# A graph kernel in fp32: all copies of x2 rows into the wide gather table move into the edge weight pass

### What is the reference?

```python
x = _layernorm(x + _L0_gnn_ref(...))                    # x1
x = _layernorm(x + _L1_gnn_ref(x, edge_index, W, b))    # x2
x = _layernorm(x + _L2_gnn_ref(x, edge_index, ...))     # x3
x = _layernorm(x + _L3_gnn_ref(x, ...))

def _L1_gnn_ref(x, edge_index, W, b):
    agg = segment_sum(x[src], dst)
    return relu((x + agg) @ W + b)

def _L2_gnn_ref(x, edge_index, ...):
    h = gelu(concatenate([x[row], x[col]]) @ mlp_w1 + mlp_b1)
    edge_weight = sigmoid(h @ mlp_w2 + mlp_b2)[:, 0]
    deg = segment_sum(concatenate([edge_weight, ones]), col_f)
    dinv = rsqrt(deg)
    xt = x @ conv_w
    return segment_sum(xt[row_f] * (dinv[row_f] * ew_f * dinv[col_f])[:, None], col_f) + conv_b
```

### Which lines change?

The second store of pass 1 is dropped, with the two waits on it. In pass 2 the copy from `xa` is made for every group, not for odd ones alone, and every reload of an `xa` buffer waits for the copy of its former rows. The bytes moved are the same; 66 copies of 192 KB move from pass 1 to pass 2.

```diff
 def copy_rows(g, u, n):
-    if g % 2:
-        sp.wait_ge(xa_in[u], xa_count(2, u, n))
-        sp.dma_start(by_tile(x2w[cut(g, GN), 0:D]), xa[:, u, :, :]).then_inc(copied[u], 16)
-
-def store_twice(g, u, n):
-    store_of(sp, 1)(g, u, n)
-    if g % 2 == 0:
-        sp.dma_start(x2w[cut(g, GN), 0:D].rearrange("(p j) d -> p j d", j=J), o[:, u % 4, :, :]).then_inc(copied[u % 4], 16)
+    sp.wait_ge(xa_in[u], xa_count(2, u, n))
+    sp.dma_start(by_tile(x2w[cut(g, GN), 0:D]), xa[:, u, :, :]).then_inc(copied[u], 16)
...
-stores = [(STORE_LAG[p], store_twice if p == 1 else store_of(sp, p))] if STORE_LAG[p] is not None else ...
+stores = [(STORE_LAG[p], store_of(sp, p))] if STORE_LAG[p] is not None else ...
...
 if ps["out"] is None:
     sp.wait_ge(dinv_ready, 1)
     sp.wait_ge(col_out, 16 * J * BATCHES)
-    for q in range(1, RING, 2):
+    for q in range(RING):
         sp.wait_ge(copied[q], 16 * uses(q, RING))
-for q in range(0, 4 if p == 1 else 0, 2):
-    sp.wait_ge(copied[q], 16 * uses(q, 4))
...
 act.wait_ge(stored[u % 4], stored_before(p, u, n))
-if p == 1 and g % 2 == 0 and not early(g, 4):
-    act.wait_ge(copied[u % 4], (n * 2 + u // 4) * 16)
...
 def load_nodes(g, u, n):
     if not early(g, RING):
         act.wait_ge(xd_done.sem, xd_done.at(2, g - RING))
-        if g % 2:
-            act.wait_ge(copied[u], n * 16)
+        act.wait_ge(copied[u], n * 16)
     act.dma_start(xa[:, u, :, :], by_tile(x2[cut(g, GN), :])).then_inc(xa_in[u], 16)
```

More of the change, by code:

```diff
@@ L670, in store_mix @@
                     sp.dma_start(xh[cut(g, GN), :].rearrange("(p j) d -> p (j d)", j=J), flat(hx, u % 4)).then_inc(mixed[u % 4], 16)
-                stores = [(STORE_LAG[p], store_twice if p == 1 else store_of(sp, p))] if STORE_LAG[p] is not None else [(10, store_mix)] if p == 5 else []
+                stores = [(STORE_LAG[p], store_of(sp, p))] if STORE_LAG[p] is not None else [(10, store_mix)] if p == 5 else []
                 if p in XE_PASSES:
```

### What did one profiled run look like?

One profiled execution on the slowest core, in us unless ns is written; L12 is line 12 of the kernel. 1 busy time (PEld: TensorE's weight loads), 2 busy tenths in 40 slices (PEclk: granted clock), 3 DMA queues, 4 the chain that ended last, 5 costly groups with the idle time before them and its releaser, 6 DMA issues.

```text
span 2836.7 us, 64896 instructions
## 1 busy us (share of the span) xinstructions
PE 2484.5 (88%) x18991; PEld 2191.1 (77%) x18991; DVE 2245.9 (79%) x9800; ACT 1482.7 (52%) x4143; POOL 1915.5 (68%) x1950
## 2 busy tenths in 40 slices
PE   6999999967777759999799999699996888878887
PEld 5889999856666658888577777588886887878887
DVE  7999998559999968888689998688885545467776
ACT  0111111049999967777444444599993111135655
POOL 5555555149999977777566664577775777767776
PEclk9999999989999989999899999899998999999999
DMA  3233332146666648998778888477776989866765
GB/s 97 83 87 91 88 91 80 51 111 168 173 174 168 162 136 250 252 250 252 185 188 185 188 184 164 125 207 204 204 205 205 278 276 280 276 220 208 217 209 180
DMA packets 632838, 507.33 MB, mean 179 GB/s; under 512 B 152106, under 2 KB 605122, under 8 KB 632469
## 3 DMA queue, kind: packets, MB, share of 16 engines
q1 hardware_dynamic: 415980, 288.27, 36.4%
q0 software_dynamic: 48192, 98.93, 15.0%
q10 hardware_dynamic: 168297, 115.75, 13.2%
HBM read 308.85 MB, written 193.82 MB: 177 GB/s over the span
## 4 chain that ended last, share of the span: by engine, by line
PE 27%; ACT 11%; DMA 11%; POOL 7%; issue 6%; DVE 2%; SPq 0%; ACTq 0%; POOLq 0%; DVEq 0%
POOL G L830 7%; PE bank L1565 5%; DMA xh<-hx 5%; ACT o L891 5%; PE bank L1477 4%; ACT r L971 4%; DMA G<-x,rec_tab 3%; PE bank L1573 3%; DMA G<-h,rec_tab 3%; PE bank L1581 2%; PE bank L1473 2%; PE bank L1544 2%; PE bank L1574 2%; PE bank L1492 2%; PE bank L1498 2%
## 5 line engine op out<-in xcount | busy, mean ns | idle before, releaser
L830 POOL DMA_INDIRECT G<-x,rec_tab x786 | 751.0, 955 | 341.2 <-issue 191.2
L1417 PE MATMUL bank<-w_rel,xm 128*128 128x128 f32 x3920 | 493.4, 281 | 0.0
L1477 PE MATMUL bank<-G,S 128*128 128x128 f32 x3144 | 486.3, 278 | 0.0
L1417 PEld LDWEIGHTS bank<-w_rel,xm 128*128 128x128 f32 x3920 | 456.0, 193 | 13.1
L1477 PEld LDWEIGHTS bank<-G,S 128*128 128x128 f32 x3144 | 421.5, 195 | 0.0
L891 ACT ACTIVATE o<-r,nbb,rsb 128x128 f32<-128x128 f32 x786 | 329.5, 483 | 22.2 <-issue 11.3
L830 POOL DMA_INDIRECT G<-x2w,rec_tab x262 | 255.8, 976 | 119.8 <-issue 75.0
L830 POOL DMA_INDIRECT G<-h,rec_tab x262 | 247.3, 944 | 92.4 <-issue 66.5
L1043 DVE SCALAR_TENSOR_TENSOR xm<-typ_bc,bank 128x512 f32<-128x512 bf16 x490 | 296.4, 669 | 0.0
L741 POOL DMA_INDIRECT gat<-in_x_dram,src_c x196 | 210.9, 1076 | 113.3 <-PE bank L1405 53.4
L849 ACT ACTIVATE msum<-bank 128x512 f32<-128x512 f32 x49 | 29.3, 597 | 489.7 <-PE bank L1417 489.7
(11 more groups left out here) (197 smaller groups left out, 5881.6 us busy)
## 6 DMA issues: line engine op xcount, KB each, us to landing
xa<-x SPq DMA_DIRECT2D x393, 192.0 KB
x<-o SPq DMA_DIRECT2D x262, 192.0 KB
x<-o ACTq DMA_DIRECT2D x131, 192.0 KB
xa<-x ACTq DMA_DIRECT2D x131, 192.0 KB
h<-o ACTq DMA_DIRECT2D x131, 192.0 KB
xh<-hx SPq DMA_DIRECT2D x131, 192.0 KB
xa<-xh SPq DMA_DIRECT2D x131, 192.0 KB
xa<-in_x_dram SPq DMA_DIRECT2D x130, 192.0 KB
```

The source lines that it names most:

```text
L830: pool.indirect_dma_start(G[:, u, k, 0:W if p == 4 else D], None, ps["gather"], bass.IndirectOffsetOnAxis(ap=rec_tab[:, g, k, 0:1], axis=0 ...
L1417: ins = nc.tensor.matmul(to, xm[:, b % 2, r_, c * MC:(c + 1) * MC], w_rel[:, r_ * D:(r_ + 1) * D], start=False, stop=(r_ == R - 1))
L1477: ins = nc.tensor.matmul(bj(u % 4)[:, j, :], tile_S(u, k)[:, j, :], G[:, u, k, 0:D], start=False, stop=(k == K - 1))
```

### How fast was the old version?

| what | value |
|---|---|
| median of 3 runs | 2838.62 us (2838.36 to 2840.34) |
| the profiled execution | 2838.47 us, its span 2836.7 us |
| busy in the span | TensorE 88%, VectorE 79%, GpSimd 68%, ScalarE 52% |
| bytes moved by DMA | 507.33 MB, 179 GB/s on average |
| pass 1, pass 2 | about 1050 to 1370 us, about 1370 to 1790 us |

### Faster or slower?

Run time went up by 1.9%.

The changed kernel takes 2893.9 us (2892.19 to 2895.76, 4 runs) against 2838.5 us: the ratio is 1.019, with a 95% interval of 1.0178 to 1.0203. It is 55 us slower, where 8 us slower was forecast.

The account below looks back on a forecast made before the run. GpSimd and TensorE were taken to pace pass 1, TensorE and then the DMA engines pass 2. The sum was 2838.6 - 2 + 10 = 2847 us, slower by 0.3%, with a range of 2835 to 2870 us.

Parts of the forecast that it names:

- Pass 1 hardly gains: Pass 1, paced by GpSimd's gathers and TensorE: only its end moves, 1 to 3 us earlier, taken as 2 us.
- nobody waits for the DMA engines there: Pass 1: DMA engines at 0.90 hold nobody up, so 66 stores fewer free nothing in the middle.
- Pass 2 pays: Edge weight pass: added copies make the DMA engines the limit for much of its length, costing 10 us.
- the term of 10 us: Pass 2: 3% of some 330 us lost as the DMA share, 0.86 before, becomes 0.96 to 1.03.
- The cost of a copy: Pass 2: each added copy takes 16 engine-us of the DMA engines, or 10 if all transfers are alike.
- waits of TensorE for rows or of ScalarE for copies: Pass 2: the form in which the 10 us of stalls from full DMA engines were expected to appear.

### Why was the prediction wrong?

**The main cause.** The change moves 66 copies into the edge weight pass (pass 2), in which SyncE already issues two destination row loads a group and the column stores, all in program order. With the added copies it becomes the pace of the pass, which goes from 420 to 475 us. From 1450 to 1750 us its issue instructions take 241 us (194 before), and the time that it waits for node rows falls from 42.0 to 2.9 us. In the middle of the pass 82% of the chain of waits is SyncE's instructions, where it was all matmuls. VectorE gets its destination rows late (39.8 us of waits in 300, none listed before). With half of each destination row load on the same queue left out and every copy in place, the kernel took 2839.6 us against 2842.1 of before: the whole loss was gone. With as much DMA engine time taken off ScalarE's queue instead, half of the loss stayed (2868.3 us). With only 33 copies moved the kernel was 0.73% slower, against 1.9% with 66.

**Pass 1 hardly gains: right.** It was said that GpSimd's gathers and TensorE pace pass 1, from which the copies are taken, and that only its end moves, by 1 to 3 us. The DMA share there fell from 0.90 to 0.74, the gathers kept to 40 or 41 in 50 us, and the next pass began 1.2 us earlier. One reading was rough: that nobody waits for the DMA engines there. From 1100 to 1300 us waits for gathered rows to land were 9.4% of the chain before and 2.7% after.

**Pass 2 pays: right in sign, and in place.** The forecast put the cost into the edge weight pass, and all of the loss is there.

**The step that failed: what limits pass 2, and so the term of 10 us.** The prediction took the 16 DMA engines as one pool, added 10 to 16 engine-microseconds for a copy to a share of 0.86, came to 0.96 to 1.03, and charged 3% of some 330 us for the time in which the pool would be the limit. The term measured 54.5 us. The cost of a copy was not what failed: 384 packets at 39 ns make 15 engine-microseconds, and the engine time of a group rose from 41 to 49, which at 3.0 us a group would be a share of 1.01 to 1.02. If the pool had been the limit, that excess would be worth 5 to 8 us (an estimate from these shares). But the pass fell back to 3.5 us a group with the engines at 0.88. The kernel with halved destination rows is at full pace at 0.94 and 198 GB/s, and the changed kernel itself kept full pace at 0.90 before its first column store. The time of the issuing queue was never added up, although SyncE's issues can be read from the timeline: 194 us for the 100 groups in 300 us before, 1.9 us of each 3.0, with 0.42 us a group left in which SyncE waited for node rows.

**The waits were named too loosely.** The expected stalls were "waits of TensorE for rows or of ScalarE for copies". It was VectorE that waited for destination rows. ScalarE's new wait on every copy before a node row buffer is loaded anew shows in the whole pass as two waits of 3.6 us together.

**The pool still has a part.** With half of each node row load left out, which lightens ScalarE's queue alone, the kernel took 2868.3 us: half of the loss came back with nothing changed in SyncE's queue. And with every second copy issued by ScalarE, SyncE had the transfers of the kernel before and still spent 230 of 300 us in issues, 1.73 us in each copy instead of 0.84. So how long an issue lasts depends also on what other queues give to the DMA engines; how, the traces don't show. The Trainium skill, page Trainium Kernel Development and Optimization, section Key Constraints, says that transfers issued from SyncE, ScalarE and GpSimd all run on the same 16 engines and that issuing from several only saves the issuing engine's time. That half of the loss came back by relief of another queue agrees with the first part; here the issuing engine's time was the larger part of the matter.

**Moving work to another issuing engine helped little.** With half of the copies issued by ScalarE the kernel took 2878.4 us, with the column stores issued by ScalarE 2879.3 us. The first freed SyncE hardly, the second wholly (162 of 300 us in issues), and both put holds into ScalarE, which has activations to do in between (33 and 83 us of 300 in which its last activation of a group came late behind issues).

**Not the form of the copies alone.** An extra store for every second group, added to pass 2 of the kernel before, cost 10 us with the bytes of a copy in dense packets of 1536 bytes (a single run) and 17 us with 384 packets of 256 bytes (a single run). With 384 packets of 512 bytes into a table of 128 columns it cost 1.2% of the time, about 33 us; into the wide table, as the change does, 1.9%. The last difference may be the row pitch of 516 bytes; that was not separated.

**What stays open.** Why one issue lasts 4 us and the next 0.4 is not shown. Of the 15 issues of the changed kernel over 2.5 us from 1450 to 1750 us, 14 stand first or second behind a column store of 4-byte elements. The holds went with these stores to ScalarE when they were moved (a node row load issued there took 1.10 us instead of 0.38), and the loss began only after the first of them. That they fill up what the queue can hold is a guess, and no run leaves them out of the changed kernel. The DMA shares are means over the 16 engines; whether a single one was full is not in the traces either. With node row loads of 128 packets of 1536 bytes in place of 384 of 512 on ScalarE's queue the ratio to before stayed at 1.0216, at a DMA share of 0.82. The engines were hardly relieved there, and why it was not even a little faster isn't settled.

### What carries over to other kernels?

Before moving transfers to another stage, add up the issuing engine's own time in that stage, holds included, beside the DMA share: an in-order queue can be the limit while the DMA engines have room. Look at what else stands in that queue and who waits for it; a transfer that nobody waits for soon, as the copies here, delays those behind it. An engine with work of its own in the chain is a poor place to move issues that are held, while lightening the small loads that share the queue won back everything here; that was done by leaving out half of them, so it shows where the time goes and is no remedy as it stands.

### What did the runs show of the hardware?

- From 1450 to 1750 us the issue of a transfer on SyncE took 0.33 to 0.5 us in half of the cases and up to 4.1 us in the others, the longest first or second behind a store of single 4-byte elements.
- Mean busy time per packet over 1450 to 1750 us: on SyncE's queue 35 to 42 ns for 512 bytes, 18 ns for 256 bytes (stores), 67 ns for 1536 bytes (stores), 9 to 10 ns for 4 bytes; on ScalarE's 31 to 32 ns for 512 bytes, 22 ns for 256 bytes and 89 ns for 1536 bytes (loads). Fewer and longer packets saved engine time in the store (8.6 engine-microseconds for 128, by 128 x 67 ns) and almost none in the load.
- A mean DMA share of 0.86 was no sign of room for these copies, and one of 0.94 no sign of trouble: the queue that the transfers stood in made the difference.
- TensorE's granted clock was 1.00 over 1450 to 1750 us in the kernel before, all at 2.4 GHz, and 0.95 in the changed one, which is about a tenth of the time at 1.2 GHz. There it was 1.00 from 1390 to 1490 us and 0.91 from 1490 to 1510 us, with TensorE busy 18.21 of those 20 us. Over the 300 us it ran 2065 matmuls in 277 busy us against 2387 in 300. SyncE, not TensorE, stands in the chain there, so this is taken as a consequence; what the lower clock adds to the loss was not separated.
